# Expert FFN: registers for four tiles at once, y on side-by-side planes of W2, W2 loaded and scaled earlier

**Trace summary.** How to read it: one execution, slowest core, us unless ns; L and a number is a source line. 1 busy time by engine, 2 the same in 40 slices (tenths; PEclk the granted TensorE clock), 3 DMA queues, 4 the chain that set the end, 5 groups by cost and what they waited for, 6 DMA issues and landing times.

```text
span 816.9 us, 18013 instructions
## 1 busy us (share of the span) xinstructions
PE 718.3 (88%) x5502; PEld 482.7 (59%) x5502; DVE 603.0 (74%) x1781; ACT 514.4 (63%) x1153; POOL 342.4 (42%) x437
## 2 busy tenths in 40 slices
PE   9866777778999999999999999999999988777773
PEld 7755666665555655655655655655655546566662
DVE  7767343557899999999989989989989885433331
ACT  4676354446877867867867867867867764234330
POOL 6062634422434435435435435435436333432332
PEclk9997999999999999999999999999999999899998
DMA  9810222211000000000000000000000100311100
GB/s 257 261 39 11 68 52 68 59 39 40 2 1 1 2 1 11 4 1 11 4 1 11 4 1 11 4 1 11 4 2 14 41 1 21 84 44 38 40 27 2
DMA packets 31034, 26.49 MB, mean 32 GB/s; under 512 B 5002, under 2 KB 26160, under 8 KB 30945
## 3 DMA queue, kind: packets, MB, share of 16 engines
q1 hardware_dynamic: 26496, 18.67, 8.3%
q0 software_dynamic: 3520, 6.40, 3.0%
q10 hardware_dynamic: 928, 0.27, 0.2%
HBM read 15.78 MB, written 10.47 MB: 32 GB/s over the span
## 4 chain that ended last, share of the span: by engine, by line
PE 54%; DVE 29%; issue 8%; ACT 3%; POOL 2%; DMA 1%; another core or an unknown queue 1%; POOLq 0%; SPq 0%; ACTq 0%; DVEq 0%
PE bank L1591 14%; PE bank L1592 13%; PE bank L1593 11%; DVE neg_max L1473 9%; DVE probsT_lo L1482 8%; PE bank L1844 8%; DVE neg_max_unscaled L1476 3%; PE bank L1636 2%; PE bank L1658 2%; DMA rows<-in_L_attn_x 1%; PE bank L1645 1%; DVE hT_lo L1325 1%; POOL rows L633 1%; PE bank L1887 1%
## 5 line engine op out<-in xcount | busy, mean ns | idle before, releaser
L649 POOL TENSOR_SCALAR probs<-probs,row_inv 128x512 f32<-128x512 f32 x256 | 178.3, 697 | 273.1 <-DVE row_inv L1487 271.8
L880 ACT ACTIVATE probs<-bank,neg_max_unscaled,unscale_bits 128x512 f32<-128x512 f32 x256 | 199.2, 778 | 116.7 <-DVE neg_max_unscaled L1476 114.8
L1473 DVE TENSOR_REDUCE neg_max<-bank 128x1 f32<-128x512 f32 x256 | 176.0, 687 | 24.3 <-PE bank L1593 18.9
L1482 DVE TENSOR_TENSOR probsT_lo<-bank,probsT_hi 128x512 f16<-128x512 f32 x256 | 174.5, 682 | 2.1 <-ACT probsT_hi L887 2.1
L1844 PEld LDWEIGHTS bank<-ident,probs 128*128 128x128 f32 x1024 | 125.5, 141 | 64.3 <-issue 18.0
L1844 PE MATMUL bank<-ident,probs 128*128 128x128 f32 x1024 | 154.7, 274 | 7.5 <-DVE probsT_lo L1482 7.5
L887 ACT ACTIVATE probsT_hi<-bank 128x512 f16<-128x512 f32 x256 | 150.4, 587 | 1.7 <-PE bank L1844 1.7
L1591 PE MATMUL bank<-probsT_hi,vw_hi 128*128 128x512 f16 x256 | 97.6, 381 | 7.6 <-DVE probsT_lo L1482 6.7
L1325 DVE SCALAR_TENSOR_TENSOR hT_lo<-bank,hT_hi 128x512 f16<-128x512 f32 x78 | 53.8, 690 | 64.9 <-ACT hT_hi L834 61.3
L1591 PE MATMUL bank<-m_hi,xT_hi 128*128 128x512 f16 x256 | 97.0, 379 | 0.2 <-ACT probs L880 0.2
L1593 PE MATMUL bank<-probsT_hi,vw_lo 128*128 128x512 f16 x256 | 97.0, 379 | 0.0
(11 more groups left out here) (257 smaller groups left out, 1348.7 us busy)
## 6 DMA issues: line engine op xcount, KB each, us to landing
w_raw<-in_L_ffn_w SPq DMA_DIRECT2D x16, 256.0 KB, 7.0
x_packed<-slot_rows SPq DMA_DIRECT2D x39, 65.5 KB
slot_rows<-slots SPq DMA_DIRECT2D x39, 65.5 KB
x_stats<-rows SPq DMA_DIRECT2D x4, 524.0 KB, 10.1
rows<-x_packed SPq DMA_DIRECT2D x8, 262.0 KB, 2.6
rows<-in_L_attn_x SPq DMA_DIRECT2D x4, 512.0 KB, 8.4
slot_rows<-x_stats,row_of_slot POOLq DMA_INDIRECT x39, 2.6
out<-slot_rows POOLq DMA_INDIRECT x39, 2.3
```

The costliest lines, as they stand in the source:

```text
L649: pool.tensor_scalar(PR[:, u % 4, :], PR[:, u % 4, :], RI[:, u % 4:u % 4 + 1], 2.0 ** P_BITS, ALU.mult, ALU.mult).then_inc(normed, 1)
L880: act.activation(PR[:, n % 4, :], score_bank(n)[:, :], ACT.Exp, bias=NMS[:, n % 4:n % 4 + 1], scale=MUN, accum_out=SU[:, n % 4:n % 4 + 1]) ...
L1473: v.tensor_reduce(NM[:, n % 4:n % 4 + 1], score_bank(n)[:, :], AX.X, ALU.max, negate=True)\
L1482: v.tensor_tensor(PTL[at], BK[2 + u % 2][:, :].rearrange("p (c q) -> p c q", c=KC), PTH[at], ALU.subtract).then_inc(pT_lo, 1)
```

**Timings so far.**

- median of 3 runs: 811.62 us
- lowest to highest: 810.26 to 819.16 us
- profiled execution: 818.73 us
- its span: 816.9 us

**Reference program.**

```python
def ffn(x):          # x: layernorm of the rows
    top = argmax(x @ gate_w.T + gate_b + expert_bias, axis=-1)
    out = zeros_like(x)
    for e in range(8):
        h = relu(x @ w1[e] + b1[e])
        out += (top == e)[..., None] * (h @ w2[e] + b2[e])
    return out

x = x + 0.5 * ffn(layernorm(x))
x = x + attention(layernorm(x), context, Wq, Wk, Wv, Wout, bout)
x = x + 0.5 * ffn(layernorm(x))
```

**Change tried.** TensorE loads the expert numbers of four tiles with one instruction, once for h and y together. W2's high and low halves lie side by side for each expert and chunk, so that one matmul of 256 columns multiplies the high half of h with both into two halves of a bank; the low half of h with W2's high half goes to the first half as before. VectorE adds the two halves to the rows in two instructions, with h's low half between them. W2 is loaded ahead of the heads' weights, its scale comes from the sum of all squares of W2 (three activations with an accumulated sum, and one matmul) instead of its largest column, and both scales are made together before the first FFN. The squares of W1 and the waits around the first steps move accordingly.

```diff
-        W2H = sb("w2_hi", [P, E, FC, D], fp16)
-        W2L = sb("w2_lo", [P, E, FC, D], fp16)
+        W2HL = sb("w2_hi_lo", [P, E, FC, 2, D], fp16)
...
+        BATCHES = [*range(0, EARLY, BATCH), *range(EARLY, SLOTS, BATCH)]
...
-        W_SUMS_BANK, W_SUMS = [1, 3], [slice(F // 2, F), slice(0, F // 2)]
-        SUMS_AT = {2: [0, 1, 2, 3], 3: [4, 5, 6, 7, 8]}
-        W1_SQUARES_AT = {0: [3, 4], 1: [5, 6], 2: [7]}
-        WEIGHTS_SCALED, W2_SUMMED, PICKS_MADE = 13, 8, 5
-        W2_SQUARES = {4: [0, 1, 2], 5: [3, 4, 5]}
-        W2_SQUARES_LAST = [6, 7]
+        W_SUMS_BANK, W1_PLACE, W2_PLACE = 1, slice(F // 2, F), slice(F // 4, F // 4 + 3)
+        W1_SQUARES_AT = {0: [0, 1], 1: [2, 3], 2: [4, 5], 3: [6, 7]}
+        WEIGHTS_SUMMED, WEIGHTS_SCALED, PICKS_MADE = 2, 7, 5
...
+        def experts_of(eng, tiles_):
+
+            regs = []
+            for j in range(tiles_.start, tiles_.stop):
+                registers[0] += 1
+                regs.append(eng.alloc_register(f"loaded{registers[0]}"))
+            eng.reg_load(regs, ET[0:1, tiles_])
+            return [eng.snap(reg, donate=True, min_val=0, max_val=E - 1) for reg in regs]
...
-        W2_SCALE_AT = 1
-        W2_HIGHS = {2: [0, 1], 3: [2], 4: [3], 5: [4, 5], 6: [6], 7: [7]}
-        W2_LOWS = {3: [0], 4: [1], 5: [2], 6: [3], 7: [4]}
+        W2_HIGHS = {1: [2, 3], 2: [4], 3: [5], 4: [6], 5: [7]}
+        W2_LOWS = {2: [0], 3: [1], 4: [2], 5: [3], 6: [4]}
...
+            for k in range(len(W2_PARTS)):
+                load_w2(k)
             load_heads(0)
             for e in range(E):
                 load_w1(e)
             load_heads(1)
             for c in range(NCH):
                 store_stats(c)
-            for k in range(len(W2_PARTS)):
-                load_w2(k)
...
-            def w2_square(e):
-                part = [k for k in range(len(W2_PARTS)) if e in W2_PARTS[k]][0]
-                act.wait_ge(w2_in[part], 16 * len(W2_PARTS[part]))
-                square(E + 1 + e, slice(0, P), W2RAW[:, e, :, :].rearrange("p c d -> p (c d)"))
+            def w2_square(k):
+
+                part = W2_PARTS[k]
+                act.wait_ge(w2_in[k], 16 * len(part))
+                with nc.allow_low_precision(reason="a bound with a margin"):
+                    act.activation(W2HL[:, part.start:part.stop, :, 0, :], W2RAW[:, part.start:part.stop, :, :], ACT.Square,
+                                   scale=2.0 ** (H_BITS - W2_BITS), accum_out=SQ2[:, k:k + 1]).then_inc(w2_squares, 1)
...
-            w1_square(0)
+            w2_square(0)
             wT_evac(0)
...
-            w1_square(1)
-            w1_square(2)
+            w2_square(1)
+            w2_square(2)
...
-            def largest_column(k):
-
-                dve.wait_ge(w_sums_ps, W1_SUMS + E * k)
-                link(v.tensor_reduce(WMAX[:, k:k + 1], BK[W_SUMS_BANK[k]][:, W_SUMS[k]], AX.X, ALU.max), w_scale_step, w_count)
-
-            def weight_scale(k, most):
-                link(v.tensor_scalar(WEXP[:, k:k + 1], WMAX[:, k:k + 1].bitcast(i32), 23, None, ALU.arith_shift_right),
+            def weight_scales():
+
+                dve.wait_ge(w_sums_ps, W1_SUMS + 1)
+                link(v.tensor_reduce(WMAX[:, 0:1], BK[W_SUMS_BANK][:, W1_PLACE], AX.X, ALU.max), w_scale_step, w_count)
+                link(v.tensor_reduce(WMAX[:, 1:2], BK[W_SUMS_BANK][:, W2_PLACE], AX.X, ALU.add), w_scale_step, w_count)
+                link(v.tensor_scalar(WEXP[:, :], WMAX[:, :].bitcast(i32), 23, None, ALU.arith_shift_right),
                      w_scale_step, w_count)
-                link(v.tensor_scalar(WSCE[:, k:k + 1], WEXP[:, k:k + 1], float(LEAST_EXP), -1.0, ALU.max, ALU.mult),
+                link(v.tensor_scalar(WSCE[:, :], WEXP[:, :], float(LEAST_EXP), -1.0, ALU.max, ALU.mult),
                      w_scale_step, w_count)
-                link(v.tensor_scalar(WSCE[:, k:k + 1], WSCE[:, k:k + 1], float(2 * (127 + most) + 126), None, ALU.add),
+                link(v.tensor_scalar(WSCE[:, :], WSCE[:, :], float(2 * (127 + H_BITS) + 126), None, ALU.add),
                      w_scale_step, w_count)
-                link(v.tensor_scalar(WSCE[:, k:k + 1], WSCE[:, k:k + 1], 1, None, ALU.arith_shift_right),
-                     w_scale_step, w_count)
-                link(v.tensor_scalar(WSCI[:, k:k + 1], WSCE[:, k:k + 1], 23, None, ALU.logical_shift_left),
-                     w_scale_step, w_count)
+                link(v.tensor_scalar(WSCE[:, :], WSCE[:, :], 1, None, ALU.arith_shift_right), w_scale_step, w_count)
+                link(v.tensor_scalar(WSCI[:, :], WSCE[:, :], 23, None, ALU.logical_shift_left), w_scale_step, w_count)
...
-                                               op0=ALU.mult, op1=ALU.add).then_inc(s_fin, 1)
+                                               op0=ALU.mult, op1=ALU.add).then_inc(s_yhi, 1)
...
+                    if live(m, 5):
+                        j = m - 5
+                        row = XS[:, j % R, 0:D]
+                        dve.wait_ge(s_yhi, SLOTS * r + j + 1)
+                        v.scalar_tensor_tensor(out=row, in0=BK[6 + j % 2][:, D:2 * D], scalar=YUN, in1=row,
+                                               op0=ALU.mult, op1=ALU.add).then_inc(s_fin, 1)
...
-                        pe.wait_ge(bias_scaled, 1)
-                        pe.wait_ge(bias_zero, PICKS_MADE)
+                        pe.wait_ge(w_scale_step, WEIGHTS_SUMMED)
...
-                        e1 = expert(pe, m - 1)
+                    if live(m, 1) and m - 1 in BATCHES:
+                        some = slice(m - 1, min([b for b in BATCHES if b > m - 1] + [SLOTS]))
+                        loaded.update(zip(range(some.start, some.stop), experts_of(pe, some)))
                     if live(m, 4):
                         j = m - 4
-                        e = expert(pe, j)
+                        e = loaded.pop(j)
...
                         y_ = BK[6 + j % 2][:, 0:D].unsqueeze(1)
-                        pe.matmul(y_, PICK[:, ds(e, 1), :], BIAS[:, F:F + D].unsqueeze(1), start=True, stop=False)
+                        both = BK[6 + j % 2][:, 0:2 * D].rearrange("p (a s d) -> p a s d", a=1, s=2)
                         for c in range(FC):
-                            last = three(y_, HTH[:, j % 3, c * P:(c + 1) * P], HTL[:, j % 3, c * P:(c + 1) * P],
-                                         W2H[:, ds(e, 1), c, :], W2L[:, ds(e, 1), c, :], False, c == FC - 1)
+                            own = slice(c * P, (c + 1) * P)
+                            pe.matmul(both, HTH[:, j % 3, own], W2HL[:, ds(e, 1), c, :, :], start=(c == 0), stop=False)
+                            last = pe.matmul(y_, HTL[:, j % 3, own], W2HL[:, ds(e, 1), c, 0, :], start=False,
+                                             stop=(c == FC - 1))
+                            if c == 0:
+                                pe.matmul(y_, PICK[:, ds(e, 1), :], BIAS[:, F:F + D].unsqueeze(1), start=False, stop=False)
...
                         j = m - 1
+                        e1 = loaded[j]
+                        if r == 0 and j == 0:
+                            pe.wait_ge(bias_scaled, 1)
+                            pe.wait_ge(bias_zero, PICKS_MADE)
                         if r == 0 and j < E:
                             pe.wait_ge(w1_lo, j + 1)
-                        if r == 0 and j == 1:
-                            pe.wait_ge(w_scale_step, W2_SUMMED)
...
-                    if r == 0 and m == 0:
-                        pe.wait_ge(head_kept, 2 * BEFORE_FFN)
-                        for e in range(W2_SQUARES_LAST[0]):
-                            column_sums(W1_SUMS + e)
...
-                if k == 0:
-                    pe.wait_ge(totals_kept, 1)
-                    pe.wait_ge(table_step[0], 1)
                 pe.wait_ge(w_squares, k + 1)
-                rows_, part = E if k == E else P, k >= W1_SUMS
-                own, squares = W_SUMS[part], WSQ[:, k % 8, :]
-                first, end = (W1_SUMS, W1_SUMS + E - 1) if k >= W1_SUMS else (0, W1_SUMS - 1)
-                width = own.stop - own.start
-                for at in range(0, F, width):
-                    last = pe.matmul(BK[W_SUMS_BANK[part]][:, own], ONES[0:rows_, :], squares[0:rows_, at:at + width],
-                                     start=(k == first and at == 0), stop=(k == end and at == F - width))
+                rows_ = E if k == E else P
+                for half in range(2):
+                    last = pe.matmul(BK[W_SUMS_BANK][:, W1_PLACE], ONES[0:rows_, :],
+                                     WSQ[0:rows_, k % 8, half * F // 2:(half + 1) * F // 2],
+                                     start=(k == 0 and half == 0), stop=(k == W1_SUMS - 1 and half == 1))
                 last.then_inc(w_sums_ps, 1)
+
+            def w2_sum():
+
+                pe.wait_ge(totals_kept, 1)
+                pe.wait_ge(table_step[0], 1)
+                pe.wait_ge(w2_squares, len(W2_PARTS))
```

(39 more changed lines are left out.)

**Estimate beforehand.** The tensor engine was taken to set the pace in both expert stages: 0.5 us (hole) and 0.2 us (y) over 78 tiles give 55 us, less a quarter in the first FFN, about 45 us; predicted 768 us, range 750 to 793.

**Outcome.** Change in run time: -7.9%.

The kernel after takes 748.55 us (median of 4 runs, 747.24 to 751.78) against 811.33 us before (median of 4): a ratio of 0.9213, 95% interval 0.9148 to 0.9278. It is 62.8 us faster. I had forecast 768 us (43 us faster) with a range from 750 to 793, so the direction was right and the size was too small.

A forecast was written before the change was run, and what follows sets the result against it.

The forecast's parts named there:

- That TensorE sets the pace, and that its hole ahead of y: Both expert stages: register loads make the hole; eight loads become one, shrinking it from 0.72 to about 0.2 us a tile.
- What y gains from side-by-side planes: In y, 8 matmuls and a bias instead of 12; a chunk falls from 0.25 to about 0.19 us, 0.2 a tile.
- The deduction for the store chain in the first FFN: Each row store waits for the one before; floor near 2.5 us a tile, so a quarter is taken off there.
- The second VectorE sum: In each tile, a further sum of 0.34 us on VectorE that makes each row store start later.
- The start counted as even: W2's column sums leave the chain (2.56 us one stretch), but earlier W2 may delay the first heads as much; counted nothing.
- The strongest rival: Hole is address arithmetic; sums and stores hold 3.1 us a tile; W2 delays heads 8 us: about 820 us; slower 0.03.

The follow-up runs named there:

- the first two parts only: The kernel before with registers loaded for four tiles at once and y side by side with two sums; W2's load, squares and scale as before: 747.30 us.
- the third part: W2 loaded and its scale made ahead of the heads; the kernel before with the change's other parts but without this took 747.30 us.
- y by three matmuls: The kernel after with y made by three matmuls of 128 columns again, from the same side-by-side planes, and one VectorE sum: 778.51 us.

**Why the forecast had the direction and missed the size.**

**The main cause of the gain** is that TensorE's sequencer, the part that hands the instructions to the array, does less register work inside the FFNs: fewer loads of expert numbers, and fewer addresses made from them. The reference point is that a tile took 3.19 us and takes 2.28 us; 78 tiles times 0.91 us is 71 us, of which 62.8 us are left in the medians after the uneven starts and ends. With the batched registers alone the kernel took 776.2 us (34.4 us less than before), with y side by side alone 783.2 us (28.3 us less), with both and nothing else 747.3 us, as much as the whole change.

**That TensorE sets the pace, and that its hole ahead of y (from the last matmul of h to y's first) is the loading of registers**: right. The forecast gave 0.5 us a tile to it. With batches alone a tile fell from 3.19 and 3.28 us (the middle 16 tiles of the second and of the first FFN) to 2.71 us, which is that, and 34.4 us of the 39 us that 78 tiles would give arrived. The batches start anew at tile 17, and from there on the price goes by registers: 0.37 us for one, 1.1 us for four, about 2.1 us for eight. Ahead of tile 17 it does not: four registers from tile 4, 8 or 12 load in 0.33 to 0.37 us, as one does. Loading the number once instead of twice gave 28.9 us by itself, batches of four over batches of one gave 8.5 us, and eight gave nothing more.

**What y gains from side-by-side planes**: right in sign, sized at 0.2 us a tile, and that is the first failed step. Alone it made the kernel 28.3 us faster, and y put back to three matmuls made the kernel after 30 us slower: 0.36 to 0.38 us a tile, 12 to 14 us more than forecast in all. I had read the 0.25 us of three matmuls as the array's time for 384 columns and looked for savings in the number of matmuls. The columns are the same after, and at the array's pace three matmuls of 128 take 0.17 us too: with y's addresses fixed to one expert they did, and the kernel fell from 778.5 to 736.7 us. The missing 0.08 us a chunk were the register operation that makes the second address. Side by side, one address serves both matmuls of a chunk. In the second FFN the matmuls of y take 0.36 us a tile less (1.06 to 0.70 us from the first start to the last, mean of 20 tiles). The transpose and h, whose matmuls did not change, take 0.12 us less (1.17 to 1.05 us from y's last start to h's last), a gain that the forecast had at nothing: h's first two matmuls start 0.12 us apart before (732.12 and 732.24 us) and 0.05 us apart after (691.76 and 691.81 us), as if the sequencer came out of y further ahead, which no run tested by itself.

**The deduction for the store chain in the first FFN**: 10 us taken off, next to nothing lost; this is the second failed step. The 4.86 us of three stores hold two distances from store to store, 2.7 and 1.8 us, 2.3 us on average, and a floor of 2.5 us with the group loads would have held the first FFN above the pace that it reached. The deduction was also more than its own rule, a quarter of the first FFN's 27 us being 7 us. After the change both FFNs run at 2.28 to 2.29 us. With all register work taken from TensorE, the second FFN went on to 1.8 us and the first stopped at 2.2 us with the stores in its chain, 2.1 us each. The chain is a real limit and lies at or just below the present pace: it cost next to nothing. The first FFN's smaller gain as a whole (30.0 us against 37.5 us in the traces) has other reasons: y of the third tile waits 6 us for VectorE at its start after the change, and the second FFN of the profiled execution before has one tile of 7.2 us. The second VectorE sum, which I expected to make it worse, has no price: cut to 2 columns the kernel took 748.6 us.

**The start counted as even**: right as a sum. W2 ahead of the heads' weights moved ScalarE's first head from 24.0 to 29.9 us, and the work that left the later heads made up for it. With the first two parts only, the kernel took 747.3 us beside 749.6 us for the whole change on the same chip, with intervals that overlap: the third part is worth nothing that can be measured. Within it, the load order matters: with the new squares but W2's load put back behind the heads the kernel took 761.9 us, since ScalarE then waits 15.7 us for W2.

**The sum again**, with what was measured: 34.4 us for the registers and 28.3 us for y make 62.7 us. That they meet the 62.8 us so closely is in part luck, as the first is known to some 6 us. The forecast had 39 us and 16 us less 10 us, and rounded down to 43 us. **The strongest rival**, address arithmetic instead of loads, was half true in a way that helped: both exist, and the change removes some of each. With y's addresses fixed to one expert, a hole without a load fell from 0.22 to 0.06 us.

What stays open: why four registers from tile 17, 21, 25, 29 or 33 take 1.0 us or more and four from tile 4, 8 or 12 a third of that. The first tile's number is a multiple of four only in the latter, but they are also the earlier ones, and no kernel had batches from tile 16 or 20.

**What to carry to other kernels.**

When matmuls take their operands' addresses from registers, count the sequencer's own instructions on the engine's queue, loads and register operations, beside the matmuls: three matmuls in 0.25 us were the array's pace of 0.17 us plus one more address. Load a register once and keep it for all uses, and lay planes that are read together so that one address serves them; batching loads beyond that brought little here, 8.5 us for four and nothing for eight. Look at each load and not at the median of all: if the ten slow loads of four registers took 0.35 us like the quick ones instead of 1.05 us, 7 us more would be won, an estimate from these rows that no run tests. And a chain of stores that each wait for the one before has to be measured at its own pace, while it is not the limit, before it is put into a sum.

**What the runs showed of the hardware.**

Four take 0.33 to 0.37 us from tile 4, 8 or 12 and 1.00 to 1.20 us from tile 17 on; eight take 0.60 us from tile 8 and 1.95 to 2.07 us from tiles 17 and 25. The holes grow by 0.37 us for one, and by 1.1 and 2.1 us for the slow loads of four and eight. The Trainium skill, page "DMA: Bandwidth & Descriptors", section "Latency and other measured facts", gives about 600 ns as the floor of a `tensor_load`; the traces here show 0.30 us for one register on TensorE and 0.27 us on SyncE, so the measurement decides.
- A register operation of 32 or 46 ns between two matmuls of 128 columns can move the second from 0.06 to 0.12 us after the first (y by three matmuls). In h, which has four matmuls a chunk, the chunk takes 0.24 us in spite of them, near the 0.22 us of four distances of 0.056 us.
- Moving a load behind the matmuls of 256 columns did not hide it (751.2 us): only two matmuls were still to start when it began.
